# Attention inside a macaron block: normalised tokens drained by one scalar copy with their parts made on GpSimd, and a new order of projections, query rotations and query turns

**Trace summary.** The page is one execution under the profiler, slowest core; times in us unless marked ns, Lnnn a source line. Parts: engine busy times, 40 slices in busy tenths (PEclk is TensorE's granted clock), DMA queues, the critical chain, the costliest instruction groups (busy, mean ns, idle before and its releaser), DMA issues. The chain is left out here.

```text
span 2945.0 us, 41970 instructions
## 1 busy us (share of the span) xinstructions
PE 2774.5 (94%) x15648; PEld 2219.8 (75%) x15648; DVE 1855.7 (63%) x3511; ACT 1144.5 (39%) x2432; POOL 271.1 (9%) x299
## 2 busy tenths in 40 slices
PE   7999999999999977888888899799999999999998
PEld 6888888888888865566655666688888888888887
DVE  5667567766765555656555656566765676576665
ACT  3233323333333324666555667232333233333331
POOL 0000000000000002344322441000000000000000
PEclk9999999999999998999999999899999999999999
DMA  3211211222031020000000000322031112112100
GB/s 128 87 43 58 86 43 43 80 75 68 22 115 43 15 81 28 1 12 26 26 26 30 12 12 23 115 87 70 18 126 44 43 59 87 51 47 100 44 14 29
DMA packets 65023, 156.13 MB, mean 53 GB/s; under 512 B 6864, under 2 KB 6992, under 8 KB 64592
## 3 DMA queue, kind: packets, MB, share of 16 engines
q1 hardware_dynamic: 64848, 153.77, 15.6%
HBM read 128.58 MB, written 25.17 MB: 52 GB/s over the span
## 5 line engine op out<-in xcount | busy, mean ns | idle before, releaser
L348 PE MATMUL bank<-xnt_h,wgu_h 128*128 128x512 f32 x2048 | 803.9, 393 | 10.2 <-issue 7.4
L348 PE MATMUL bank<-xnt_h,wgu_l 128*128 128x512 f32 x2048 | 799.6, 390 | 0.0
L348 PE MATMUL bank<-xnt_l,wgu_h 128*128 128x512 f32 x2048 | 799.2, 390 | 0.0
L505 DVE TENSOR_TENSOR h<-bank,sg 128x512 f32<-128x512 f32 x256 | 176.9, 691 | 600.0 <-PE bank L348 585.5
L348 PEld LDWEIGHTS bank<-xnt_h,wgu_h 128*128 128x128 f32 x2048 | 385.8, 188 | 90.6 <-issue 8.3
L348 PEld LDWEIGHTS bank<-xnt_h,wgu_l 128*128 128x128 f32 x2048 | 385.4, 188 | 80.7
L348 PEld LDWEIGHTS bank<-xnt_l,wgu_h 128*128 128x128 f32 x2048 | 385.9, 188 | 78.7
L444 ACT ACTIVATE mag<-h 128x512 f32<-128x512 f32 x256 | 162.0, 633 | 702.6 <-DVE h L505 702.6
L367 PE MATMUL bank<-wd_h,hs_h 128*128 128x512 f32 x1024 | 400.7, 391 | 9.1 <-DVE hs_l L540 9.1
L367 PE MATMUL bank<-wd_h,hs_l 128*128 128x512 f32 x1024 | 399.9, 391 | 0.0
L367 PE MATMUL bank<-wd_l,hs_h 128*128 128x512 f32 x1024 | 399.9, 391 | 0.0
(11 more groups left out here) (111 smaller groups left out, 3153.9 us busy)
## 6 DMA issues: line engine op xcount, KB each, us to landing
raw_gu<-in_w_gu SPq DMA_DIRECT2D x128, 512.0 KB, 4.8
raw_d<-in_w_d SPq DMA_DIRECT2D x128, 256.0 KB, 2.6
x_mid<-x_sb SPq DMA_DIRECT2D x64, 256.0 KB, 2.0
x_sb<-in_x SPq DMA_DIRECT2D x32, 256.0 KB, 4.6
x_sb<-x_mid SPq DMA_DIRECT2D x8, 1024.0 KB, 6.0
x_sb<-x_mid SPq DMA_DIRECT2D x32, 256.0 KB, 4.5
out<-x_sb SPq DMA_DIRECT2D x32, 256.0 KB, 2.1
probs<-in_w_q SPq DMA_DIRECT2D x1, 1024.0 KB, 5.5
```

Of the source, the lines that this page charges most:

```text
L348: last = pe.matmul(ps, w[:, r, kind, k], xs[:, b, k], start=(i == 0), stop=(i == 3 * KD - 1))
L505: v.tensor_tensor(h[:, r], bank[UP + r % 2][:, :], sg[:, r % 2], ALU.mult).then_inc(h_done, 1)
```

**Old kernel.**

| | before |
|---|---|
| time, median of 3 | 2944.04 us (2939.98 to 2944.64) |
| profiled execution, time / span | 2946.8 us / 2945.0 us |
| TensorE busy | 2774.5 us (94%) |
| VectorE busy | 1855.7 us (63%) |
| ScalarE busy | 1144.5 us (39%) |
| GpSimd busy | 271.1 us (9%) |
| 1370 to 1460 us, inside attention (90 us): TensorE / VectorE / ScalarE / GpSimd busy | 76.81 / 52.04 / 54.96 / 29.07 us |
| granted TensorE clock in that stretch | 0.94 |

**Reference program.**

```python
def _L0_attn_ref(hidden_states, w_q, w_kv, w_proj, b_proj):
    # 8 batches x 512 tokens x 512 features; 16 query heads of 32 share one key and one value head
    q = hidden_states @ w_q.T
    kv = hidden_states @ w_kv.T
    k, v = jnp.split(kv, 2, axis=-1)
    q = q.reshape(B, S, N_HEADS, HEAD_DIM).transpose(0, 2, 1, 3)
    ...
    q = apply_rotary(q, pos, xscale)
    k = apply_rotary(k, pos, 1.0 / xscale)
    attn = jnp.einsum('bnih,bjh->bnij', q, k)
    attn = jnp.where(causal, -jnp.finfo(attn.dtype).max, attn)
    attn = jax.nn.softmax(attn, axis=-1)
    out = jnp.einsum('bnij,bjd->bind', attn, v)
    return out.reshape(B, S, N_HEADS * HEAD_DIM) @ w_proj.T + b_proj

x = x + 0.5 * _L0_ffn_ref(_layernorm(x), w_gate, w_up, w_down)
x = x + _L0_attn_ref(_layernorm(x), w_q, w_kv, w_proj, b_proj)
x = x + 0.5 * _L0_ffn_ref(_layernorm(x), w_gate, w_up, w_down)
```

**Change tried.**

- A turned block of normalised tokens of batch 2 and later is copied by ScalarE as plain fp32 into a new SBUF tile `xt_raw` (one buffer, 128x4x128), and that copy alone frees the PSUM bank. GpSimd then makes the high part (a cast) and the low part (a subtraction) from `xt_raw`; before, ScalarE cast the high part from PSUM and VectorE subtracted the low part from PSUM, and the bank was free after both. The next copy waits until GpSimd has made the parts of the one before.
- The projections move: of the nine, eight are now in even steps and output projection 0 is in step 5.
- Each of the four query turns has a step of its own (10 to 13); before there were two in step 10 and two in step 12.
- The query rotations on GpSimd are a step later (3, 5, 7, 9), and its bias additions of the batch move from step 11 to step 1.
- ScalarE drains the key/value projection inside step 0 instead of at the start of step 1.

```diff
--- before.py
+++ after.py
@@ -116,6 +116,7 @@
     qrot = place("qrot", [P, TT, D], F32)
     qraw = place("qraw", [P, 2, D], F32)
     qtmp = place("qtmp", [P, D], F32)
+    xt_raw = place("xt_raw", [P, KD, P], F32)
     qt = place("qt", [P, NHG, S], F32)
     causal = place("causal", [P, S], F32)
     probs = place("probs", [P, 3, HG, S], F32)
@@ -153,6 +154,7 @@
         rstd_step = sem("rstd_step")
         xn_done = sem("xn_done")
         xn_turned = sem("xn_turned")
+        xt_copied = sem("xt_copied")
         xnt_h_done = sem("xnt_h_done")
         xnt_done = sem("xnt_done")
 
@@ -656,11 +658,11 @@
             AHEAD = 3
             ORDER = (3, 0, 2, 1)
             ON_VECTOR = ((), (1,), (1,), (1, 3))
-            TURN_X, TURN_KV, TURN_K, TURN_Q = {11: 0, 12: 1, 13: 2, 14: 3}, 1, 4, {10: (0, 1), 12: (2, 3)}
-            PROJECT = {0: ("kv", 0), 1: ("q", 0), 3: ("q", 1), 5: ("q", 2), 7: ("q", 3),
-                       9: ("out", 0), 11: ("out", 1), 13: ("out", 2), 15: ("out", 3)}
+            TURN_X, TURN_KV, TURN_K, TURN_Q = {11: 0, 12: 1, 13: 2, 14: 3}, 1, 4, {10: 0, 11: 1, 12: 2, 13: 3}
+            PROJECT = {0: ("kv", 0), 2: ("q", 0), 4: ("q", 1), 6: ("q", 2), 8: ("q", 3),
+                       5: ("out", 0), 10: ("out", 1), 12: ("out", 2), 14: ("out", 3)}
             STATS = {3: 0, 5: 1, 7: 2, 8: 3}
-            ROTATE = {2: 0, 4: 1, 6: 2, 8: 3}
+            ROTATE = {3: 0, 5: 1, 7: 2, 9: 3}
 
             def row_of(K):
                 return ORDER[K % TT]
@@ -739,8 +741,8 @@
                         next_turn("kvt", nxt)
                     if k == TURN_K:
                         next_turn("k", nxt)
-                    for hg in TURN_Q.get(k, ()):
-                        next_turn("qt", nxt, hg)
+                    if k in TURN_Q:
+                        next_turn("qt", nxt, TURN_Q[k])
 
             with nc.Block() as blk:
                 @blk.sync
@@ -815,6 +817,14 @@
                         g.wait_ge(att_h_done, G + 1)
                         g.tensor_tensor(l_of[:, G % NHG], att[:, :], h_of[:, G % NHG].bitcast(F32), ALU.subtract).then_inc(att_l_done, 1)
 
+                    def part_x(B, t):
+                        tok = slice(t * P, (t + 1) * P)
+                        g.wait_ge(xt_copied, (B - 2) * TT + t + 1)
+                        g.tensor_copy(xnt_h[:, 0, :, tok], xt_raw[:, :, :]).then_inc(xnt_h_done, 1)
+                        g.wait_ge(xnt_h_done, (B + m0) * TT + t + 1)
+                        g.tensor_tensor(xnt_l[:, 0, :, tok], xt_raw[:, :, :], xnt_h[:, 0, :, tok].bitcast(F32), ALU.subtract
+                                        ).then_inc(xnt_done, 1)
+
                     def step(K):
                         B, k = divmod(K, UNITS)
                         nxt = B + 1
@@ -825,9 +835,11 @@
                         if nxt < BATCHES:
                             if k in ROTATE:
                                 rotate_q(nxt, ROTATE[k])
-                            if k == 11:
+                            if k == 1:
                                 for t in range(TT):
                                     add_bias(nxt, t)
+                        if nxt + 1 < BATCHES and k - 1 in TURN_X:
+                            part_x(nxt + 1, TURN_X[k - 1])
                         if k == 9 and nxt + 1 < BATCHES:
                             ln_gpsimd(g, nxt + 1 + m0, 0)
 
@@ -861,7 +873,10 @@
                         return bank_of[key]
 
                     def turn_x(B, t):
-                        ps = take_turn(("x", B, t), xnt_done, (B + m0) * TT + t + 1)
+                        if B < 2:
+                            ps = take_turn(("x", B, t), xnt_done, (B + m0) * TT + t + 1)
+                        else:
+                            ps = take_turn(("x", B, t), xt_copied, (B - 2) * TT + t + 1)
                         ln_turn(pe, B + m0, t, ps)
 
                     def project_kv(B):
@@ -1004,8 +1019,8 @@
                         if K + AHEAD < ALL:
                             scores(K + AHEAD)
                         if nxt < BATCHES:
-                            for hg in TURN_Q.get(k, ()):
-                                turn_q(nxt, hg)
+                            if k in TURN_Q:
+                                turn_q(nxt, TURN_Q[k])
 
                     for t in range(TT):
                         turn_x(0, t)
@@ -1052,6 +1067,11 @@
                     def hi_x(B, t):
                         ln_hi(a, B + m0, 0, t, bank_of["x", B, t])
 
+                    def copy_x(B, t):
+                        a.wait_ge(xn_turned, (B + m0) * TT + t + 3)
+                        a.wait_ge(xnt_done, (B + m0) * TT + t)
+                        a.copy(xt_raw[:, :, :], bank_of["x", B, t][:, :].rearrange("p (k n) -> p k n", k=KD)).then_inc(xt_copied, 1)
+
                     def exps(K, s):
                         if K >= ALL:
                             return
@@ -1080,17 +1100,15 @@
                         nxt = B + 1
                         mine = [j for j in range(row_of(K) + 1) if by_scalar(row_of(K), j)]
                         if nxt < BATCHES:
-                            if k == TURN_KV:
-                                drain_kv(nxt)
                             if k == TURN_KV + 1:
                                 drain_kvtok(nxt)
                             if k == TURN_K + 1:
                                 drain_k(nxt)
                         if nxt + 1 < BATCHES and k - 1 in TURN_X:
-                            hi_x(nxt + 1, TURN_X[k - 1])
+                            copy_x(nxt + 1, TURN_X[k - 1])
                         if nxt < BATCHES:
-                            for hg in TURN_Q.get(k - 1, ()):
-                                drain_q(nxt, hg)
+                            if k - 1 in TURN_Q:
+                                drain_q(nxt, TURN_Q[k - 1])
                         if k % TT == 0 and K > 0:
                             drain_sums(K // TT - 1)
                         exps(K + 1, 2)
@@ -1098,6 +1116,8 @@
                         exps(K + 1, 3)
                         if 2 in mine:
                             copy_turned(K, 2)
+                        if k == TURN_KV - 1 and nxt < BATCHES:
+                            drain_kv(nxt)
                         exps(K + 2, 0)
                         exps(K + 2, 1)
 
@@ -1219,8 +1239,6 @@
                         if 1 in ON_VECTOR[i]:
                             copy_turned(K, 1)
                         mask_scores(K + AHEAD - 1, (2, 3))
-                        if nxt + 1 < BATCHES and k - 1 in TURN_X:
-                            lo_x(nxt + 1, TURN_X[k - 1])
                         if nxt < BATCHES and k == TURN_KV + 1:
                             keys(nxt)
                         drain_projection(B, k)
```

**Predicted.** TensorE was taken to set the pace inside attention, busy 76.81 of 90 us. Savings of 29, 9, 10 and 6 us, 54 us in sum, less 14 us of new waits, net 40 us: 2944 - 40 = 2904 us, between 2874 and 2938.

**Outcome.** Faster: a run takes 1.5% less time than it did.

| | before | after |
|---|---|---|
| time, median of 4 | 2944.34 us (2939.98 to 2945.33) | 2897.82 us (2895.75 to 2901.11) |
| profiled execution, time / span | 2946.8 / 2945.0 us | 2896.07 / 2894.2 us |
| TensorE busy | 2774.5 us (94%) | 2765.7 us (96%) |
| VectorE / ScalarE / GpSimd busy | 1855.7 / 1144.5 / 271.1 us | 1852.1 / 1135.8 / 316.5 us |
| granted TensorE clock in 1280-1370, 1370-1460, 1460-1550, 1550-1640 us | 0.94, 0.94, 0.96, 0.96 | 1.00, 1.00, 1.00, 1.00 |

The ratio is 0.9846, 95% interval 0.9829 to 0.9863: 46.5 us or 1.5% faster.

What follows compares the result with a forecast made beforehand.

Steps and rivals of the forecast that it cites:

- x waits: Attention: TensorE waits 43.4 us for the low part of x; freeing its bank earlier takes two thirds away, 29 us.
- The clock: In attention the TensorE clock drops to a lower level after x waits; fewer waits should save some 6 us.
- The order of the projections: Projections in even attention steps fill TensorE's 31.7 us of mask waits but leave odd steps thin; a third counted, 10 us.
- The earlier key/value drain: ScalarE's earlier drain of the key/value projection in attention removes TensorE's wait for it, 9 us.
- Two new waits: Step 14's fourth x copy, about 1 us, and step 12's bank of the sums, about 1.4 us; six batches, 14 us.
- The slower outcome: ScalarE blocks behind GpSimd, exponentials come late, odd steps stall TensorE 3 us each; about 2965 us, 0.09 for slower.

**Why the prediction was right, and where its reasons were not.**

The prediction was 2904 us, in a range of 2874 to 2938 us; the changed kernel took 2897.82 us. It forecast 40 us less and 46.5 us were measured. Below, "x" is a turned block of normalised tokens, the "x waits" are TensorE's waits for PSUM banks that hold one, and the "mask waits" are its waits for VectorE's masking before it can write scores. Where nothing else is said, waits are sums from 1150 to 1800 us, the attention phase's main stretch.

**The main cause: the bank of a turned x block came free too late, because VectorE's subtraction of the low part stood behind a copy and four maskings in its order.** Moving that subtraction ahead of the copy and of two of the maskings, in the kernel before and with nothing else changed, took it from 2945.5 to 2905.4 us (ratio 0.9866), and the x waits from 44.5 to 9.0 us. Mask waits and waits for exponentials rose by 12.3 us there, and TensorE was busy for 16.7 us less at the higher clock, so that both fewer gaps and the clock carry the gain. The new drain alone, one ScalarE copy with the parts made on GpSimd, does about the same: 2909.1 us from 2943.4. The prediction named two things in one term, that the drain becomes one copy instead of a cast and a subtraction, and that the subtraction stood behind four maskings, and did not tell them apart. Only the second holds: with the rest of the change kept, and cast and subtraction put back but early in VectorE's order, the kernel took 2895.6 us, no more than the change itself. Neither the SBUF copy nor GpSimd is needed for the gain.

**VectorE's load was not the cause.** With the subtraction in the changed kernel given back to VectorE, at the end of its step and read from the SBUF copy, the kernel took 2896.2 us.

**The x waits were under-counted.** The prediction took two thirds of 43.4 us away, 29 us; in the changed kernel they fell by 36 us (44.5 to 8.5). The Trainium skill, in "Perfetto Trace Analysis", section "Optimizing Tensor Performance", says that independent matmul groups should rotate through different PSUM banks, so that the emptying of one overlaps the work of the next. This kernel rotates through three, before and after; before, the emptying came too late to be hidden by that, with waits of 1.76 to 2.47 us for an x bank in one batch, because the emptying instruction stood late in its engine's order.

**The clock was under-sized by about half.** The prediction gave 6 us for it in all. In the six batches that turn x, TensorE was busy for 466.6 us before and for 454.9 us after, 11.6 us less for the same number of matmuls, and with only the subtraction moved ahead for 449.9 us, 16.7 us less (one matmul fewer in the record); the granted clock of these stretches was 0.96 before and 1.00 in both. How much of the busy time is the clock's alone is an estimate, as a new order of the work also changes how far matmuls overlap; the 16.7 us have the old order. The rows of one batch before the change show how: gaps of 1.76, 1.80 and 2.47 us between 1389 and 1408 us, then a granted clock of 0.50 (1.2 GHz) from 1409 to 1417 us with matmuls of 0.63 us in place of 0.39 us. After the change the granted clock is 1.00 in each of the four 90 us stretches, where it was 0.94 to 0.96. The Trainium skill, in "TensorE: Matmul & The Clock Gate", section "What's actually happening", says that the lower clock is the default state and activity releases it; the trace agrees, with the fall behind the gaps and the return to 1.00 within an output projection that ran without a gap.

**The order of the projections was forecast to save 10 us of mask waits; its effect was of that size, but it is not a term of its own.** With the projections put back into their old steps in the changed kernel, the time was 2909.3 us, 11 us more. With only the projections and the query rotations moved, in the kernel before, it was 2944.1 us against 2945.5 (ratio 0.9996, 0.9987 to 1.0006): the mask waits fell from 31.7 to 11.8 us, but the x waits rose from 44.5 to 47.4 us, as the late x bank now held up the output projections, for up to 2.83 us at a time. The projection in a step lets VectorE mask the widest row while TensorE is busy, and at the same time makes the x bank be needed at another point.

**The earlier key/value drain** saved 8.4 us of waits, as forecast (9 us). **Two new waits** were forecast and both came. For the bank of the sums TensorE waits 1.26 us in each batch, 8.6 us in all, against 1.4 us a batch forecast. The other was that ScalarE's copy of the fourth x block is held up by GpSimd, which first has to wait for the sums; it is there too, among ScalarE's waits after the change:

```profile
ACT xt_raw L1073 <- POOL xnt_l L825: 9.5, 12, 1.6
```

It cost TensorE 0.68 us in each of five batches, for 1 us forecast. With the projections put back, the kernel was no faster than with the new drain alone (2909.3 against 2909.1 us): the drain of the key/value projection had saved 8.4 us of waits, and 8.3 us of waits for the sums' bank stood in their place.

**The slower outcome** that the prediction named, ScalarE blocked behind GpSimd and narrow steps without cover, did not come. The narrow steps do show their price, up to 1.74 us for the masks in step 9, but once a batch; TensorE's waits for exponentials after the change are 5.4 us in all, where they were 1.3 us.

In all, the net of 40 us was near the measured 46.5 us in part by luck. The forecast was 34 us fewer waits, new ones deducted, and 6 us for the clock; in the six batches of the profiled executions, which lie 50.8 us apart, TensorE's gaps fell by 38.9 us and its busy time by 11.6 us. The x, mask and key/value waits fell there by 36.0, 13.8 and 7.1 us, for 29, 10 and 9 us forecast, and the waits for the bank of the sums rose by 7.3 us. Some 11 us of small waits that the prediction did not name, mostly for exponentials, for copies of turned exponentials and of queries and for the attention output, took most of the surplus back.

Left open: whether GpSimd's share and the SBUF copy have a use beyond this change. The best that was measured needs neither, but 2895.6, 2896.2 and 2897.8 us lie too close to be told apart.

**What to carry to other kernels.**

When a shared PSUM bank is freed late, first look where the freeing instruction stands in its engine's order, between its operand's readiness and its start: here 2.85 us, nearly all of it behind other work, for 0.69 us of work, and moving it was worth as much as rebuilding the drain on two engines. Balance the steps (here: put the projections where the masks are longest) together with the bank drains, not one by one: the same reordering was worth 11 us with the drain in time and nothing without. And count idle gaps of the bounding engine at more than their length where the granted clock falls behind them: with only the subtraction moved, gaps that were 25.7 us shorter in sum came with 42.4 us less time.

**What the runs showed of the hardware that was not expected.**

In the changed kernel GpSimd's subtraction of 128x512 elements took 1.28 us on average, where VectorE's took 0.69 us in the kernel before; the Trainium skill, in "GPSIMD Engine Reference", section "Engine selection", puts two-input elementwise work on GpSimd at about twice VectorE's time, and the trace agrees with 1.86 times. ScalarE's copies waited 9.5 us for it, but no price of it shows in the time: 2897.8 us, against 2896.2 us with the subtraction on VectorE.

With the low part in the changed kernel back on VectorE and both inputs in SBUF, one subtraction of the four in each batch took 1.10 us and the others 0.68 or 0.69 us. VectorE's timeline has a long one at 1380.95 us:

```profile
1380.95 1.10 DVE L1170 TENSOR_TENSOR xnt_l<-xt_raw,xnt_h 128x512 fp32r<-128x512 f32 x1
1383.95 0.68 DVE L1170 TENSOR_TENSOR xnt_l<-xt_raw,xnt_h 128x512 fp32r<-128x512 f32 x1
```

and GpSimd's subtraction beside it was longer as well, 1.60 us where it otherwise took 1.27 to 1.29 us:

```profile
1380.64 0.86 POOL L816 CAST xnt_h<-att 128x512 fp32r<-128x512 f32 x1 [7.58 <-DVE att L1222]
1381.59 1.60 POOL L818 TENSOR_TENSOR xnt_l<-att,xnt_h 128x512 fp32r<-128x512 f32 x1
```

In the kernel before, where one input of VectorE's subtraction comes from PSUM, all 24 took 0.684 to 0.689 us, and GpSimd's took 1.27 to 1.31 us. The cast's 0.86 us is no sign of it: once a batch it took 0.85 or 0.86 us in the kernel before too. That the two engines slow each other down when both read SBUF this way is what the two subtractions suggest. The Trainium skill, in "GPSIMD Engine Reference", section "Specifications", has GpSimd's SBUF interfaces shared with VectorE, with contention for VectorE instructions that have two SBUF inputs; the long instruction is of that kind. No run isolates it.
